# A router, its constants and the second transposes of x in an eight-core layer kernel: sums moved from GpSimd to VectorE, a tanh and transposes moved in their queues

## The chip, the cores and the metric

The kernel runs on the eight cores of one Trainium2 chip, all with the same program. Each core owns 256 of the 2048 tokens; four cores share a batch of 1024 and each of them computes the first layer for all 1024. The metric is device time in microseconds (us) of the slowest core. Engines: TensorE (PE; its weight loads are PEld), VectorE (DVE), ScalarE (ACT), GpSimd (POOL), and SyncE (SP), which here only issues DMAs.

## What is computed

```python
x = x + 0.5 * ffn(layernorm(x))        # x: (2, 1024, 128)
x = x + attention(layernorm(x))
x = x + 0.5 * ffn(layernorm(x))

def ffn(x, w1, b1, w2, b2, wr, br):    # E = 4 experts, H = 512, top 2
    logits = x @ wr + br
    topk_vals, topk_idx = top_k(logits, 2)
    gates = softmax(topk_vals)
    h = gelu(einsum('nd,edh->enh', x, w1) + b1)
    y = einsum('enh,ehd->end', h, w2) + b2
    c = einsum('eh,ehd->ed', gelu(b1), w2) + b2
    out = sum_k gates_k * (y_sel - c_sel + c.sum(0))
```

The change touches the first `ffn`: its router (logits, the choice of two experts, gates by a tanh, since a softmax of two is one) and the constant `gelu(b1) @ w2`.

## The kernel before

The program is written engine by engine, with semaphores by hand; each engine runs its own list strictly in order. Tokens lie in 8 tiles of 128, loaded in three parts (tiles 0-1, 2-3, 4-7: `X_PARTS`). Each part is normalised (`part_stats` on VectorE, `rstd` on POOL, `normalise` on VectorE), transposed by TensorE (`x_T(part)`) and split into a rounded part and a rest (`x_hi` on ScalarE, `x_lo` on VectorE) so that a product in the fast number format keeps the precision: three matmuls (hi hi, hi lo, lo hi) for each product. The weights are split in the same manner: `w1_split_hi`, `w2_split_hi` on ScalarE, `w1_split_lo`, `w2_split_lo` on POOL (the profile calls both weights `w_raw`, `w_hi`, `w_lo`).

The first layer's `ffn` is 32 units `u`. `up(u)` (TensorE) makes 128x512 of the hidden layer in one of four PSUM buffers, `gelu(u)` (ScalarE) follows, `split(u)` (VectorE) makes `h_lo`, and `down(u)` (TensorE) multiplies by w2. In iteration `u` of the unit loops TensorE runs `up(u + 3)` and then `down(u)`; ScalarE runs `gelu(u + 3)`, VectorE `split(u + 3)`. Units 0 to 3, 5 and 7 are "direct": `gelu` writes `h_full`, and `down` takes it without a split. The others take two GELU passes (`h_hi`, then `h_ps`) and `h_lo`. Units 0 to 3 are expert 0 and 4 to 7 expert 1, both for the first 512 tokens; 8 to 15 are the same experts for the other 512. `down(4)` waits for `w2_lo` of experts 0 and 1, `down(16)` for that of expert 2.

The router of each half of the tokens `g` runs on VectorE as `router_rank(g)` (5 steps) and `router_choice(g)` (6 steps, the last writes `tanh_in`), then `tanh(g)` on ScalarE, then `router_gates(g)` on VectorE (for the second half also `row_gates`); SyncE sends the gates through DRAM to all partitions. The semaphore `router` counts these steps. `b1_tile_sum(e)` on POOL multiplies w2 of expert `e` by `gelu(b1)` and adds four tiles to one (three instructions each); TensorE's `b1_shares` sums them over partitions into `prep_ps`, and `constant_columns` on VectorE makes `y_shift` of it, which the first `gate` needs. `gate(share)` scales a finished share of `down` by the gates; `gate(0)` frees the PSUM bank that `down(12)` writes.

The second use of `ffn` and the attention lie behind this and are not changed.

Of the kernel before, what the change touches and what calls it, by code (L numbers as in the profile page):

```python
# [29 lines left out]
def build(nc, x, w1, w2, consts, out):  # L30

    E, _, H = w1.shape
    D = P
# [84 lines left out]
    with ExitStack() as ctx:  # L118
# [189 lines left out]
        @block.sync  # L308
        def _(sp):
            def load_x(part):  # L310
                first, n = X_PARTS[part]
                rows = x[first * P * D:(first + n) * P * D].rearrange("(p t d) -> p t d", p=P, t=n)
                sp.dma_start(X[:, first:first + n, :], rows).then_inc(x_in[part], 16)

            def load_w1(e):
                sp.dma_start(w1_raw[:, e, :], w1[e, :, :]).then_inc(w1_in[e], 16)
# [28 lines left out]
        def _(pe):
# [202 lines left out]
            warm_up(2)  # L548
            up(0)
            up(1)  # L550
            x_T(1)
            up(2)
            router_logits(0)

            for u in range(FFN1_UNITS):
# [4 lines left out]
                if u == 5:  # L560
                    router_logits(1)
# [191 lines left out]
        def _(pool):  # L753
            gp = nc.gpsimd

            def b1_tile_sum(e):

                if e == 0:
                    pool.wait_ge(gelu_b1_done, 1)
                pool.wait_ge(w2_in[e], 16)  # L760
                wait(pool, b1_pair_done, e)
                gp.tensor_tensor(b1_prod[:], w2_raw[:, w2_tiles(e), :], gelu_b1[:, w2_tiles(e)].unsqueeze(2)
                                 .to_broadcast([P, HT, D]), ALU.mult).then_inc(b1_prod_done, 1)
                pool.wait_ge(b1_prod_done, e + 1)
                wait(pool, b1_sum_done, e)
                gp.tensor_tensor(b1_pair[:], b1_prod[:, 0:2, :], b1_prod[:, 2:4, :], ALU.add).then_inc(b1_pair_done, 1)
                pool.wait_ge(b1_pair_done, e + 1)
                gp.tensor_tensor(b1_sum[:, e, :], b1_pair[:, 0, :], b1_pair[:, 1, :], ALU.add).then_inc(b1_sum_done, 1)

# [432 lines left out]
```

## Time and profile before

| | |
|---|---|
| median of 3 runs | 105.34 us (105.06 to 105.72) |
| the profiled execution | 106.24 us |
| its span on core 3, the slowest | 104.4 us |
| spans of the other cores | 102.2 to 103.6 us |
| granted TensorE clock, mean | 0.950 on core 3, 0.967 on the others |
| busy on core 3: TensorE, VectorE, ScalarE, POOL | 90.3, 66.5, 56.6, 31.5 us |

The profiled time is 1.84 us more than its span (launch and end, outside the first and last instruction). Times in the rows below are microseconds from the span's start on core 3, unless another core is named. A row of a timeline joins equal instructions that follow one another (x4) and gives the time from the start of the first to the end of the last; in brackets stands how long the engine sat idle before, and what it then waited for. Consecutive instructions of an engine overlap by some hundredths to tenths of a microsecond in these records.

### The profile page before, as it was taken

To read this page: it belongs to the slowest core of one execution; us is meant where nothing else is said; L and a number is where in the kernel's file an instruction comes from. 1 tells how busy PE (TensorE), PEld (TensorE's weight loads), DVE (VectorE), ACT (ScalarE), POOL (GpSimd) and SP (SyncE) were. 2 spreads that over 40 slices of the span, in tenths; PEclk is the share of its full clock that TensorE was granted. 3 is DMA by queue.
4 is the path that set the end of the run, shared out by engine and by line. 5 is a ranking of instruction groups with operands and counts; after the bars stand their busy time and mean duration, and the time that the engine had idled before them with its cause. 6 is when DMAs were issued, how large, how long until landed. Compare 5 with 4: busy or idle time off the path is not lost.

```text
span 104.4 us, 1535 instructions; the slowest of 8 cores (102.2 to 104.4 us)
## 1 busy us (share of the span) xinstructions
PE 90.3 (86%) x497; PEld 74.0 (71%) x497; DVE 66.5 (64%) x189; ACT 56.6 (54%) x122; POOL 31.5 (30%) x45
## 2 busy tenths in 40 slices
PE   4958899370889999999999998999787998999990
PEld 3735697350575768867888877899364997999990
DVE  1176559995412276999999976799837965432222
ACT  0612791007841478756967767340777567685600
POOL 4032099999304000505823404080500022000000
PEclk9999999999555599999999999999999999999999
DMA  0989600000380000066000000000000000000001
GB/s 8 263 214 328 220 2 0 0 0 3 50 345 13 3 0 0 3 154 251 0 0 0 0 6 0 0 3 0 0 0 0 9 0 0 0 0 6 0 0 50
DMA packets 2888, 5.05 MB, mean 48 GB/s; under 512 B 704, under 2 KB 1600, under 8 KB 2624
## 3 DMA queue, kind: packets, MB, share of 16 engines
q1 hardware_dynamic: 2160, 4.54, 14.4%
q10 hardware_dynamic: 720, 0.41, 1.4%
q8 instruction: 4, 0.07, 0.3%
q14 instruction: 4, 0.03, 0.1%
HBM read 4.80 MB, written 0.15 MB: 47 GB/s over the span
## 4 chain that ended last, share of the span: by engine, by line
PE 55%; DVE 23%; ACT 8%; DMA 4%; POOL 4%; issue 3%; DVEq 0%; ACTq 0%
PE y_ps L404 10%; PE h_ps L372 6%; PE h_ps L369 5%; DVE ffn_normed L847 5%; PE h_ps L366 5%; DMA X<-x 4%; PE y_ps L441 4%; PE y_ps L442 4%; PE y_ps L443 4%; PE h_ps L386 3%; PE h_ps L518 3%; POOL ffn_rstd L791 2%; ACT h_ps L629 2%; PE y_ps L535 2%; ACT h_hi L625 2%
## 5 line engine op out<-in xcount | busy, mean ns | idle before, releaser
L927 DVE TENSOR_TENSOR h_lo<-h_ps,h_hi 128x512 fp32r<-128x512 f32 x22 | 14.9, 689 | 10.6 <-ACT h_ps L629 6.4
L625 ACT ACTIVATE h_hi<-h_ps,const_in 128x512 fp32r<-128x512 f32 x17 | 11.7, 690 | 10.7 <-PE h_ps L372 10.7
L366 PE MATMUL h_ps<-xT_hi,w_hi 128*128 128x512 f32 (+1 forms) x40 | 16.6, 415 | 0.5 <-ACT xT_hi L610 0.5
L629 ACT ACTIVATE h_full<-h_ps,const_in 128x256 f32<-128x256 f32 (+1 forms) x28 | 12.3, 500 | 5.2 <-PE h_ps L372 5.2
L369 PE MATMUL h_ps<-xT_hi,w_lo 128*128 128x512 f32 (+1 forms) x40 | 14.6, 366 | 0.4 <-DVE w_lo L862 0.4
L372 PE MATMUL h_ps<-xT_lo,w_hi 128*128 128x512 f32 (+1 forms) x40 | 14.8, 370 | 0.3 <-DVE xT_lo L856 0.3
L629 ACT ACTIVATE h_ps<-h_ps,const_in 128x512 f32<-128x512 f32 x22 | 14.5, 658 | 0.8 <-PE h_ps L372 0.8
L441 PE MATMUL y_ps<-h_hi,w_lo 128*128 128x512 f32 x22 | 9.5, 433 | 3.9 <-DVE h_lo L927 3.6
L404 PE MATMUL y_ps<-w_raw,h_full 128*128 128x128 f32 x96 | 12.2, 275 | 0.0
L404 PEld LDWEIGHTS y_ps<-w_raw,h_full 128*128 128x128 f32 x96 | 11.4, 192 | 0.0
L786 POOL TENSOR_TENSOR y_sum<-y_sum,y_gated 128x512 f32<-128x512 f32 x5 | 6.5, 1291 | 13.6 <-DVE y_gated L941 13.5
L366 PEld LDWEIGHTS h_ps<-xT_hi,w_hi 128*128 128x128 f32 x40 | 8.0, 199 | 3.1 <-ACT xT_hi L610 1.2
L369 PEld LDWEIGHTS h_ps<-xT_hi,w_lo 128*128 128x128 f32 x40 | 8.0, 199 | 2.6 <-issue 0.8
L372 PEld LDWEIGHTS h_ps<-xT_lo,w_hi 128*128 128x128 f32 x40 | 7.8, 194 | 2.3 <-DVE xT_lo L856 1.3
L442 PE MATMUL y_ps<-h_lo,w_hi 128*128 128x512 f32 x22 | 9.2, 417 | 0.0
L443 PE MATMUL y_ps<-h_hi,w_hi 128*128 128x512 f32 x22 | 9.2, 417 | 0.0
L791 POOL TENSOR_TENSOR ffn_rstd<-ffn_var_eps,neg_half 128x2 f32<-128x2 f32 (+2 forms) x5 | 3.6, 726 | 16.7 <-DVE ffn_var_eps L841 16.6
L441 PEld LDWEIGHTS y_ps<-h_hi,w_lo 128*128 128x128 f32 x22 | 4.4, 199 | 5.6 <-issue 4.0
L968 DVE SCALAR_TENSOR_TENSOR X<-y_ps,row_gates,X 128x128 f32<-128x128 f32 x12 | 3.7, 347 | 7.1 <-PE y_ps L404 6.9
L847 DVE TENSOR_SCALAR ffn_normed<-X,ffn_mean_var,ffn_rstd 128x128 f32<-128x128 f32 x10 | 6.2, 657 | 3.3 <-POOL ffn_rstd L791 3.3
L778 POOL TENSOR_TENSOR w_lo<-w_raw,w_hi 128x512 fp32r<-128x512 f32 x4 | 5.2, 1301 | 9.1 <-ACT w_hi L610 8.7
L438 PE MATMUL y_ps<-h_full,w_raw 128*128 128x256 f32 (+1 forms) x20 | 7.1, 473 | 0.0
(141 smaller groups left out, 173.0 us busy)
## 6 DMA issues: line engine op xcount, KB each, us to landing
gate_all<-gate_dram SPq DMA_DIRECT2D x2, 1024.0 KB, 6.3
w_raw<-w SPq DMA_DIRECT2D x7, 256.0 KB, 7.3
X<-x SPq DMA_DIRECT2D x2, 128.0 KB, 4.2
w_raw<-w ACTq DMA_DIRECT2D x2, 128.0 KB, 4.8
X<-x SPq DMA_DIRECT2D x1, 256.0 KB, 6.9
const_in<-consts ACTq DMA_DIRECT2D x1, 70.0 KB, 6.9
y<-X ACTq DMA_DIRECT2D x1, 64.0 KB, 1.6
y<-X SPq DMA_DIRECT2D x1, 64.0 KB, 1.6
```

The source lines that it names most:

```text
L366: mm(ps, hi, hi_x, start=True, stop=False)
L369: mm(ps, lo, hi_x, start=False, stop=False)
L372: last = mm(ps, hi, lo_x, start=False, stop=True)
L404: last = mm(rows_ps(share, t), h_full[:, u % NBUF, i * n + t * P:i * n + (t + 1) * P], w2_raw[:, k, :], start=False, stop=(k % HT == HT - ...
L438: last = mm(ps, w2_raw[:, k, :], h_full[:, b, cols], start=start, stop=stop)
L441: mm(ps, w2_lo[:, k, :], hi, start=start, stop=False)
L442: mm(ps, w2_hi[:, k, :], lo, start=False, stop=False)
L443: last = mm(ps, w2_hi[:, k, :], hi, start=False, stop=stop)
L625: nc.scalar.activation(h_hi[:, b, cols], h_ps[:, b, cols], ACT.Gelu, bias=b1_col[:, k:k + 1])
L629: last = nc.scalar.activation(full[:, b, cols], h_ps[:, b, cols], ACT.Gelu, bias=b1_col[:, k:k + 1])
L847: ve.tensor_scalar(dst[:, t, :], X[:, t, :], norm.mean_var[:, t, 0:1], norm.rstd[:, t:t + 1], ALU.subtract, ALU.mult).then_inc(norm.y_done, 1)
L927: ve.tensor_tensor(h_lo[:, b, :], h_ps[:, b, :], h_hi[:, b, :], ALU.subtract).then_inc(h_lo_done, 1)
```

## The change

1. `b1_tile_sum` leaves POOL. VectorE now makes the sums in four steps `j`, one in each of its iterations 4 to 7: each step has one instruction for each expert, a multiplication by a column of `gelu_b1` (step 0) or multiplication and addition (steps 1 to 3), sixteen of 128x128 in all. `b1_shares` waits for all sixteen.
2. POOL waits for the first router's `tanh_in` ahead of `w2_split_lo(0)`, and for the second router's ahead of `w1_split_lo(2)`.
3. `tanh(0)` moves from behind `gelu(3)` to behind `gelu(5)`, `tanh(1)` from behind `gelu(11)` to behind `gelu(12)`; `router_gates(0)` moves behind `h_lo(4)`; `router_rank(1)`, `router_choice(1)`, `router_gates(1)` come two, two and one iterations later. `w1_split_hi(2)` and `w2_split_hi(2)` move by one iteration.
4. `x_T(1)` goes ahead of `up(1)`; the statistics of the second part of x go ahead of the first `normalise`; `router_logits(0)` goes behind `down(0)`, `router_logits(1)` one iteration later.
5. b1 is packed with w1 on the host (first half of w1 of expert 0, b1, second half, the other experts, all in the order of the loads) instead of with the other constants.

```diff
@@ POOL
-            for e in range(E):
-                b1_tile_sum(e)
+            pool.wait_ge(router, router_ops(1) - 1)
             w2_split_lo(0)
             w2_split_lo(1)
+            pool.wait_ge(router, router_ops(2) - 1)
             w1_split_lo(2)
             w2_split_lo(2)
@@ VectorE
+            def b1_tile_sum(j):
+
+                if j == 0:
+                    dve.wait_ge(gelu_b1_done, 1)
+                for e in range(E):
+                    k = e * HT + j
+                    if j == 0:
+                        dve.wait_ge(w2_in[e], 16)
+                        ve.tensor_scalar(b1_sum[:, e, :], w2_raw[:, k, :], gelu_b1[:, k:k + 1], None,
+                                         ALU.mult).then_inc(b1_sum_step, 1)
+                    else:
+                        dve.wait_ge(b1_sum_step, (j - 1) * E + e + 1)
+                        ve.scalar_tensor_tensor(out=b1_sum[:, e, :], in0=w2_raw[:, k, :], scalar=gelu_b1[:, k:k + 1],
+                                                in1=b1_sum[:, e, :], op0=ALU.mult, op1=ALU.add).then_inc(b1_sum_step, 1)
...
+            dve.wait_ge(x_in[1], 16)
+            norm_stats(ffn_norm, *X_PARTS[1])
             normalise(ffn_norm, ffn_normed, 1, *X_PARTS[0])
-            part_stats(1)
+            norm_var(ffn_norm, 2, *X_PARTS[1], X_PARTS[1][0])
...
+                if u == 2:
+                    router_gates(0)
+                if 4 <= u < 4 + HT:
+                    b1_tile_sum(u - 4)
+                if u == 8:
+                    router_rank(1)
+                if u == 9:
+                    router_choice(1)
                 if u == 10:
+                    router_gates(1)
                     constant_columns()
                     gate(0)
...
-                if u == 0:
-                    router_gates(0)
-                if u == 6:
-                    router_rank(1)
-                if u == 7:
-                    router_choice(1)
-                if u == 9:
-                    router_gates(1)
@@ ScalarE
                 if u == 0:
                     w2_split_hi(1)
+                if u == 2:
                     tanh(0)
@@ TensorE
             up(0)
+            x_T(1)
             up(1)
-            x_T(1)
             up(2)
-            router_logits(0)
...
+                if u == 1:
+                    router_logits(0)
...
                 pe.wait_ge(router, ROUTER_OPS + 2)
+                pe.wait_ge(b1_sum_step, K)
                 for e in range(E):
-                    pe.wait_ge(b1_sum_done, e + 1)
```

POOL's queue from the first statistics of x to the last weight split ahead of the first `y_sum`, before (`b_prod`, `b_pair` and `b_sum` are the three instructions of `b1_tile_sum`):

```order
L791 TENSOR_TENSOR ffn_rstd<-ffn_var_eps,neg_half 128x4
L778 TENSOR_TENSOR w_lo<-w_raw,w_hi 128x512 x2
L762 TENSOR_TENSOR b_prod<-w_raw,gelu_b 128x512
L766 TENSOR_TENSOR b_pair<-b_prod 128x256
L768 TENSOR_TENSOR b_sum<-b_pair 128x128
...
L773 TENSOR_TENSOR w_lo<-w_raw,w_hi 128x512
L778 TENSOR_TENSOR w_lo<-w_raw,w_hi 128x512
L786 TENSOR_TENSOR y_sum<-y_sum,y_gated 128x512
```

and now:

```order
L782 TENSOR_TENSOR ffn_rstd<-ffn_var_eps,neg_half 128x4
L769 TENSOR_TENSOR w_lo<-w_raw,w_hi 128x512 x2
L764 TENSOR_TENSOR w_lo<-w_raw,w_hi 128x512
L769 TENSOR_TENSOR w_lo<-w_raw,w_hi 128x512
L777 TENSOR_TENSOR y_sum<-y_sum,y_gated 128x512
```

The twelve instructions of the sums are gone (four times three), and a wait for a router stands ahead of the pair `w_lo` of 128x512 (w2 of experts 0 and 1) and ahead of the next two (w1 and w2 of expert 2).

VectorE's queue from the end of the first router to the second one, before:

```order
L903 SCALAR_TENSOR_TENSOR tanh_in<-taken_sum,logits 128x16
L910 SCALAR_TENSOR_TENSOR gates<-tanh_out,taken 128x16
L927 TENSOR_TENSOR h_lo<-h_ps,h_hi 128x512 x2
L856 TENSOR_TENSOR xT_lo<-prep_ps,xT_hi 128x512
L927 TENSOR_TENSOR h_lo<-h_ps,h_hi 128x512 x2
L875 TENSOR_TENSOR logits_lo<-prep_ps,const_in 128x16
```

and now:

```order
L909 SCALAR_TENSOR_TENSOR tanh_in<-taken_sum,logits 128x16
L933 TENSOR_TENSOR h_lo<-h_ps,h_hi 128x512
L916 SCALAR_TENSOR_TENSOR gates<-tanh_out,taken 128x16
L933 TENSOR_TENSOR h_lo<-h_ps,h_hi 128x512
L847 TENSOR_TENSOR xT_lo<-prep_ps,xT_hi 128x512
L864 TENSOR_SCALAR b_sum<-w_raw,gelu_b 128x128 x4
L868 SCALAR_TENSOR_TENSOR b_sum<-w_raw,gelu_b,b_sum 128x128 x4
L933 TENSOR_TENSOR h_lo<-h_ps,h_hi 128x512
L868 SCALAR_TENSOR_TENSOR b_sum<-w_raw,gelu_b,b_sum 128x128 x4
L933 TENSOR_TENSOR h_lo<-h_ps,h_hi 128x512
L868 SCALAR_TENSOR_TENSOR b_sum<-w_raw,gelu_b,b_sum 128x128 x4
L933 TENSOR_TENSOR h_lo<-h_ps,h_hi 128x512
```

`h_lo(4)` stands ahead of the first gates, the sixteen sums stand between `x_lo` of the third part and `h_lo(10)`, and the second router follows one `h_lo` later.

ScalarE's queue at the first tanh (behind `w2_split_hi(1)`), before:

```order
L610 ACTIVATE w_hi<-w_raw 128x512
L658 ACTIVATE tanh_out<-tanh_in 128x16
L625 ACTIVATE h_hi<-h_ps,const_in 128x512
L629 ACTIVATE h_ps<-h_ps,const_in 128x512
L629 ACTIVATE h_full<-h_ps,const_in 128x512
L610 ACTIVATE xT_hi<-prep_ps 128x512
```

and now:

```order
L612 ACTIVATE w_hi<-w_raw 128x512
L627 ACTIVATE h_hi<-h_ps,b_col 128x512
L631 ACTIVATE h_ps<-h_ps,b_col 128x512
L631 ACTIVATE h_full<-h_ps,b_col 128x512
L660 ACTIVATE tanh_out<-tanh_in 128x16
L612 ACTIVATE xT_hi<-prep_ps 128x512
```

The two passes of `gelu(4)` and the one of `gelu(5)` stand ahead of the tanh.

## Rows read from the trace of the kernel before

**Rows 1.** The page: granted clock in 40 slices; the group of all `h_lo`.

```profile
PEclk9999999999555599999999999999999999999999
...
L927 DVE TENSOR_TENSOR h_lo<-h_ps,h_hi 128x512 fp32r<-128x512 f32 x22 | 14.9, 689 | 10.6 <-ACT h_ps L629 6.4
```

**Rows 2.** TensorE, timeline: start, duration, instruction, idle before it and its releaser.

```profile
10.71 0.38 PE L454 MATMUL y_ps<-ident,ffn_normed 128*128 128x128 f32 x2
...
12.60 0.22 PE L466 MATMUL prep_ps<-wr_parts,xT_lo 128*128 128x128 f32 x1
...
19.96 0.66 PE L454 MATMUL prep_ps<-ident,ffn_normed 128*128 128x128 f32 x4 [1.59 <-DVE logits L878]
...
26.49 0.76 PE L441 MATMUL y_ps<-h_hi,w_lo 128*128 128x512 f32 x1 [3.62 <-DVE h_lo L927]
...
29.22 0.80 PE L372 MATMUL h_ps<-xT_lo,w_hi 128*128 128x512 f32 x1 [0.26 <-DVE xT_lo L856]
...
35.79 0.52 PE L366 MATMUL h_ps<-xT_hi,w_hi 128*128 128x512 f32 x1
...
36.62 1.02 PE L438 MATMUL y_ps<-h_full,w_raw 128*128 128x512 f32 x2
...
45.05 0.50 PE L441 MATMUL y_ps<-h_hi,w_lo 128*128 128x512 f32 x1 [0.23 <-DVE y_sum L941]
```

**Rows 3.** ScalarE, timeline at the first tanh.

```profile
24.27 0.22 ACT L658 ACTIVATE tanh_out<-tanh_in 128x16 f32<-128x16 f32 x1 [8.17 <-DVE tanh_in L903]
```

**Rows 4.** VectorE, timeline from 9 to 26 us.

```profile
9.02 0.60 DVE L847 TENSOR_SCALAR ffn_normed<-X,ffn_mean_var,ffn_rstd 128x128 f32<-128x128 f32 x2 [0.37 <-POOL ffn_rstd L791]
...
15.35 4.26 DVE L847 TENSOR_SCALAR ffn_normed<-X,ffn_mean_var,ffn_rstd 128x128 f32<-128x128 f32 x4 [1.20 <-POOL ffn_rstd L791]
19.53 0.16 DVE L875 TENSOR_TENSOR logits_lo<-prep_ps,const_in 128x16 f32<-128x16 f32 x1
...
20.08 1.06 DVE L882 TENSOR_TENSOR equal<-logits 128x64 f32<-128x64 f32 x1
...
23.75 0.49 DVE L903 SCALAR_TENSOR_TENSOR tanh_in<-taken_sum,logits 128x16 f32<-128x16 f32 x1
...
25.65 0.69 DVE L927 TENSOR_TENSOR h_lo<-h_ps,h_hi 128x512 fp32r<-128x512 f32 x1 [0.88 <-ACT h_ps L629]
```

**Rows 5.** POOL, timeline from 15 to 44 us.

```profile
15.21 2.52 POOL L778 TENSOR_TENSOR w_lo<-w_raw,w_hi 128x512 fp32r<-128x512 f32 x2
...
20.02 1.04 POOL L762 TENSOR_TENSOR b_prod<-w_raw,gelu_b 128x512 f32<-128x512 f32 x1
...
41.88 1.34 POOL L778 TENSOR_TENSOR w_lo<-w_raw,w_hi 128x512 fp32r<-128x512 f32 x1 [8.70 <-ACT w_hi L610]
```

**Rows 6.** VectorE, timeline from 36 to 45 us: the second router to `gate(0)`.

```profile
36.63 0.16 DVE L875 TENSOR_TENSOR logits_lo<-prep_ps,const_in 128x16 f32<-128x16 f32 x1
...
37.43 0.23 DVE L886 TENSOR_TENSOR equal<-equal,before 128x64 f32<-128x64 f32 x1
...
38.71 0.21 DVE L893 TENSOR_TENSOR greater<-greater,equal 128x64 f32<-128x64 f32 x1
...
39.70 0.17 DVE L903 SCALAR_TENSOR_TENSOR tanh_in<-taken_sum,logits 128x16 f32<-128x16 f32 x1
...
41.90 0.17 DVE L910 SCALAR_TENSOR_TENSOR gates<-tanh_out,taken 128x16 f32<-128x16 f32 x1
42.10 1.15 DVE L914 TENSOR_SCALAR row_gates<-gates 128x16 f32<-128x16 f32 x1
...
43.91 1.08 DVE L941 SCALAR_TENSOR_TENSOR y_sum<-y_ps,y_shift,gate_all 128x512 f32<-128x512 f32 x1
```

**Rows 7.** VectorE, timeline at 83 us: the form nearest to the new sums.

```profile
83.49 0.61 DVE L1037 SCALAR_TENSOR_TENSOR X<-w_sum_all,vac_share,X 128x128 f32<-128x128 f32 x2
```

**Rows 8.** TensorE of core 0, timeline at `down(4)` and `down(12)`.

```profile
26.19 0.47 PE L441 MATMUL y_ps<-h_hi,w_lo 128*128 128x512 f32 x1 [3.61 <-DVE h_lo L927]
...
44.21 0.50 PE L441 MATMUL y_ps<-h_hi,w_lo 128*128 128x512 f32 x1 [0.34 <-DVE y_sum L941]
```

More of the change, by code:

```diff
@@ L30, in build @@
 def build(nc, x, w1, w2, consts, out):
-    E, _, H = w1.shape
+    E, H = w2.shape[0], w2.shape[2] * P
     D = P
@@ L128, in build @@
         const_in = sb("const_in", [P, consts.shape[1]])
-        b1_col, b2_col = const_in[:, 0:K], const_in[:, K:K + E]
-        wr_raw, br_all = const_in[:, K + E:K + 2 * E], const_in[:, K + 2 * E:K + 3 * E]
-        W_T = const_in[:, K + 3 * E:K + 3 * E + D]
+        b2_col, wr_raw, br_all = (const_in[:, i * E:(i + 1) * E] for i in range(3))
+        W_T = const_in[:, 3 * E:3 * E + D]
+        b1_col = sb("b1_col", [P, K])
         gelu_b1 = sb("gelu_b1", [P, K])
-        b1_prod, b1_pair, b1_sum = sb("b1_prod", [P, HT, D]), sb("b1_pair", [P, 2, D]), sb("b1_sum", [P, E, D])
+        b1_sum = sb("b1_sum", [P, E, D])
         wr_parts = sb("wr_parts", [P, LOGIT_W], F32R)
@@ L197, in build @@
             sem(n) for n in ("w1_hi_done", "w2_hi_done", "w1_lo_done", "w2_lo_done"))
-        b1_prod_done, b1_pair_done, b1_sum_done = sem("b1_prod_done"), sem("b1_pair_done"), sem("b1_sum_done")
+        b1_sum_step = sem("b1_sum_step")
         gelu_b1_done, const_ps, c_step, w_sum_ps, w_sum_done = (
@@ L315, in load_w1 @@
             def load_w1(e):
-                sp.dma_start(w1_raw[:, e, :], w1[e, :, :]).then_inc(w1_in[e], 16)
+                block = w1[P * (e * H + K):P * ((e + 1) * H + K)].rearrange("(p h) -> p h", p=P)
+                sp.dma_start(w1_raw[:, e, :], block).then_inc(w1_in[e], 16)
             def load_w2(e):
@@ L557, in _ @@
                     x_T(OWN_PART - 1)
+                if u == 1:
+                    router_logits(0)
                 if u + LAG < FFN1_UNITS:
                     up(u + LAG)
-                if u == 5:
+                if u == 6:
                     router_logits(1)
@@ L690, in load_w1_first @@
                 cols = slice(half * H // 2, (half + 1) * H // 2)
-                act.dma_start(w1_raw[:, 0, cols], w1[0, :, cols]).then_inc(w1_first_in[half], 16)
+                first = P * half * (H // 2 + K)
+                block = w1[first:first + P * H // 2].rearrange("(p h) -> p h", p=P)
+                act.dma_start(w1_raw[:, 0, cols], block).then_inc(w1_first_in[half], 16)
             load_w1_first(0)
-            act.dma_start(b1_col, consts[:, 0:K]).then_inc(b1_in, 16)
+            act.dma_start(b1_col[:], w1[P * H // 2:P * (H // 2 + K)].rearrange("(p k) -> p k", p=P)).then_inc(b1_in, 16)
             load_w1_first(1)
-            act.dma_start(const_in[:, K:], consts[:, K:]).then_inc(consts_in, 16)
+            act.dma_start(const_in[:], consts).then_inc(consts_in, 16)
             load_gelu_table()
@@ L705, in _ @@
             gelu(1)
-            nc.scalar.activation(gelu_b1[:], b1_col, ACT.Gelu).then_inc(gelu_b1_done, 1)
+            nc.scalar.activation(gelu_b1[:], b1_col[:], ACT.Gelu).then_inc(gelu_b1_done, 1)
             w2_split_hi(0)
@@ L716, in _ @@
                     w2_split_hi(1)
+                if u == 2:
                     tanh(0)
-                if u == 5:
+                if u == 6:
                     w1_split_hi(2)
                 if u == 8:
+                    w2_split_hi(2)
+                if u == 9:
                     tanh(1)
-                if u == 9:
-                    w2_split_hi(2)
             aT_copy(0)
@@ L754, in _ @@
             gp = nc.gpsimd
[L756 to L768, printed above, removed]
             def w1_split_lo(e):
@@ L1077, in _ @@
             for u in range(FFN1_UNITS):
+                if u == 2:
+                    router_gates(0)
                 if u == 4:
                     x_lo(OWN_PART - 1)
+                if 4 <= u < 4 + HT:
+                    b1_tile_sum(u - 4)
+                if u == 8:
+                    router_rank(1)
+                if u == 9:
+                    router_choice(1)
                 if u == 10:
+                    router_gates(1)
                     constant_columns()
@@ L1097, in _ @@
                     split(u + LAG)
-                if u == 0:
-                    router_gates(0)
-                if u == 6:
-                    router_rank(1)
-                if u == 7:
-                    router_choice(1)
-                if u == 9:
-                    router_gates(1)
                 if u == 13:
@@ L1173 @@
     OWN = T // PER_BATCH
-    w1_l = np.ascontiguousarray(w1)
+    half = H // 2
+    b1_l = b1.reshape(E * HT, P).T
+    w1_l = np.concatenate([a.reshape(-1) for a in (w1[0, :, :half], b1_l, w1[0, :, half:], w1[1:])])
     w2_l = np.ascontiguousarray(w2.reshape(E, HT, P, D).transpose(0, 2, 1, 3))
     consts = np.ascontiguousarray(np.concatenate(
-        [b1.reshape(E * HT, P).T, b2.T, wr, np.broadcast_to(br, (P, E)), W.T], axis=1))
+        [b2.T, wr, np.broadcast_to(br, (P, E)), W.T], axis=1))
     in_maps = []
```

## Prediction

> **What bounds the kernel now.** I read the granted clock first, then the chain that ended last, then each engine's timeline up to 46 us. All eight cores show one picture; the profiled core 3 serves for the sum.
>
> From 45 us on, the chain is TensorE almost throughout, with waits of some tenths; nothing in the change touches that part. The time to win lies ahead of it. The clock line shows TensorE at half speed (1.2 GHz) in four of forty slices of 2.61 us [rows 1], and in it TensorE works on from `down(4)` at 26.49 to `up(10)` at 35.79 with one wait of 0.26. Just ahead it stood still 3.62 us, until `down(4)` got its `h_lo` [rows 2]. That `h_lo` came late for two reasons that lie one behind the other. ScalarE sat 8.17 us before `tanh(0)`, with `gelu(4)` queued behind it [rows 3], and it waited for VectorE's router, which ran its last step only at 23.75 [rows 4].
>
> Why was the router late? Four `normalise` instructions took 4.26 us from 15.35, where two of the same form took 0.60 at 9.02 [rows 4]. `equal` took 1.06 us at 20.08, ending as POOL's `b_prod` of 20.02 ends [rows 4, 5]; the first router stands at 19.53 to 24.24. The same steps for the second half of the tokens, with POOL idle, took 1.03 us for `router_rank` (36.63 to 37.66) and 1.16 for `router_choice` (38.71 to 39.87) [rows 6]. So VectorE's instructions on SBUF operands wait for POOL's, and POOL was working from 15.21 on with hardly a break [rows 5].
>
> **The change part by part.**
>
> *Start.* `norm_stats(1)` moves into VectorE's wait for the first `rstd`, so aggregate, `rstd(2)` and `normalise(2)` come 0.4 us sooner: 9.02 becomes 8.6, done 9.2 [rows 4]. `x_T(1)`, which stood behind `up(1)` at 10.71 [rows 2], follows `up(0)` and can go at 9.3. That is 1.4 us sooner, and `x_hi(1)`, `gelu(0)`, `w1_split_hi(1)`, POOL's `w1_lo(1)`, `rstd(3)` and `normalise(3)` (15.35) follow it one to one: 15.35 becomes 13.95. The second half of the first statistics needs `x_in[1]`, issued 0.42 us behind `x_in[0]`; the stats queue behind `w1_first_lo(0)` anyway, so I price that wait at nothing; if it showed, a few tenths of the 0.4 would go. The new packing of b1 and w1 moves the same bytes in the same row sizes: nothing, within 0.3 us either way, as ScalarE's first split waits for its half of w1 while TensorE is not yet served.
>
> *POOL idle.* Twelve `b1` instructions leave POOL and the two `w2_lo` wait for the router. `normalise(3)` then costs four at the pace of 9.02 [rows 4], 1.1 us instead of 4.26, to 15.0; rank and choice 2.2 instead of 4.7 [rows 4, 6], to 17.2. The two `w2_lo` take 2.52 us [rows 5] and now start here, ending at 19.8, and `down(4)` needs both: this is a new wait. TensorE itself arrives at nearly that time: its work from the logits at 12.60 to the end of `up(7)` is 19.96-1.59-12.60 = 5.8 plus 26.49-3.62-19.96 = 2.9 us [rows 2], pipeline ends included; laid on an `up(2)` that ends 1.4 sooner (11.2) it ends by 19.5 to 19.9. The 1.59 us wait for `x_T(2)` is gone.
>
> *Tanh.* `gelu(4)` and `gelu(5)` run when `up(4)` and `up(5)` end, near 14.5 and 15.7; `h_lo(4)` then follows the router at 17.2, not 25.65 [rows 4]. Alone this move is worth little: `h_lo(4)` stands behind the router on VectorE in both orders, so without the quiet POOL only the 1.4 us from 24.24 to 25.65 would go. `gates(0)`, delayed until `h_lo(4)`, feeds a gate broadcast that `gate(0)` needs only some 15 us later.
>
> So `down(4)` moves from 26.49 to 19.8, by 6.7 us. With no long stop ahead of it I expect the full clock. At half clock TensorE worked 35.79-26.49-0.26 = 9.0 us [rows 2], so 4.5 us come back. From `down(4)` to `down(12)` it took 45.05-26.49 = 18.56 us [rows 2]; less 4.5, and less small waits of about half a microsecond, 13.4 remain. TensorE alone would be at `down(12)` by 33.2.
>
> *Sums on VectorE.* Sixteen instructions on 128x128 join its queue in four groups. None is in the trace. The nearest row is the two of 128x128 with a column scalar and two SBUF operands that take 0.61 us together [rows 7], so 0.27 to 0.31 each. I take 0.27 (pipelined, POOL idle): 4.3 us. The bounds are 0.25 and, if POOL disturbs them as it did `normalise`, 1.06. They lie where VectorE waits for GELUs (10.6 us of waits ahead of `h_lo`, nearly all after 25 us [rows 1]), and by the same durations end near 26.1, half a microsecond before `h_lo(10)` can start. With 0.1 more each, 1.1 us would show.
>
> *Second router, gate(0).* This, not TensorE, sets `down(12)`, by my sum. From `down(4)` to `up(10)` TensorE needs those 9.0 us halved, 4.5, plus 0.8 (35.79 to 36.62) [rows 2]: 25.3 with its drain. The GELU pair takes 1.2 (from the end of tanh at 24.49 to 25.65) [rows 3, 4], with a hop: 26.6. VectorE then has `h_lo(10)` 0.6, rank 1.03, `h_lo(11)` 0.6, choice 1.16, `h_lo(12)` 0.6: 30.6. But `tanh_in(1)`, at 30.0, releases POOL's `w1_lo(2)` and `w2_lo(2)`, at 1.26 to 1.34 each [rows 5], and `gates(1)` and `row_gates` fall under them. Before, `row_gates` took 1.15 us under such an instruction and ended with it, while `gates(1)`, started level with it, took 0.17 [rows 5, 6]. Here POOL is already running, as with `equal`, so I let both wait: 31.4, then 32.7. Constants add 0.7 (43.25 to 43.91), `gate(0)` 1.08 [rows 6]: 34.45, and `down(12)` starts at 34.5, with TensorE waiting 1.3 us. By the row of 0.17 alone it would be 1.2 us sooner.
> The Trainium skill (GPSIMD Engine Reference, 8. Key points) says that GpSimd contends with VectorE instructions in a two-port mode or with two SBUF inputs. `gates` has two: by that rule the sum stands, though the row of 0.17 disagrees with it.
>
> Gain on core 3: 45.05-34.5 = 10.55 us. Everything behind `down(12)` keeps its distance to `gate(0)`, as the queues there are unchanged: `gate_in[1]` keeps its lead over `gate(2)`. The profiled execution took 106.24 us (span 104.4 and 1.84 around it) and would take 95.7. Core 0 stood 0.30 us ahead at `down(4)` and 0.84 at `down(12)` [rows 8], so gains 10.0. The median of the runs shown is 105.34, 0.9 below the profiled one; less 10.0 to 10.55 that is 94.8 to 95.3. **Forecast: 95.1 us**, with its own range 94.4 to 96.0.
>
> **The rivals.**
>
> A. *No POOL stop at the second gates.* VectorE slips in between POOL's instructions, as at 41.90 [rows 6]. TensorE is bound at 33.2 to 33.5: 93.9 us (93.2 to 94.4). Chance 0.2.
>
> B. *VectorE becomes the bound.* If each sum costs 0.37 instead of 0.27, or a wait between steps shows, 1.1 us are added ahead of rank(1), and as much at `b1_shares`, since it waits for rank's logits: 96.0 to 98.0. For it speaks that VectorE is already busy without a gap in 45 to 60 us; against it, the slack between GELUs. Chance 0.18.
>
> C. *The clock falls all the same.* TensorE still has two short waits, 0.3 at `down(4)` and 1.3 at `down(12)`. A half-clock stretch like the old one costs 4.5: 99.6 us. Against it: the 1.59 us stop at 18.4 [rows 2] left the clock up. Chance 0.07.
> The Trainium skill (TensorE: Matmul & The Clock Gate, What's actually happening) has it that "the default state is throttled, and activity releases the throttle", so a stop would cost again; the stop of 1.59 us here did not.
>
> D. *The slow instructions are VectorE's own,* not POOL's doing. Then `normalise` and the first router stay slow, and each of the sixteen sums costs 1.06: 17.0 us, of which at most 10.6-0.88 = 9.7 fit into old waits [rows 1, 4]. Against the 7.3 left over stand the 1.4 of the start and 1.4 of the tanh: 105.34 + 4.5 = 109.8 us, slower than before. It decides from (9.7+2.8)/16 = 0.78 us a sum upward. The second router's rows speak plainly against it [rows 6]. Chance 0.03.
>
> E. *The change doesn't do what it says*: POOL is idle but the router stays at 4.7 us (dependent steps, not contention). `down(4)` comes 2.5 us later, its wait grows to 2.8, and the clock falls: about 102. Chance 0.02.
>
> **How the numbers follow.** Forecast 0.5, A 0.2, B 0.18, C 0.07, D 0.03, E 0.02. The range takes in the forecast, A and B: 93.2 to 98.0, leaving out 0.12. About 1% is what a measurement of this kernel can tell from no change. Faster by over 1% are all but D and a little of E: 0.96; within 1% 0.01; slower 0.03.
>
> **What would show it.** The profile after should have: no half clock between 20 and 40 us; four `normalise` in about 1.1 us; tanh_in(0) near 17.2; two `w2_lo` from there to 19.8 and `down(4)` right behind; sixteen sums of about 0.27 to 0.35 us; `row_gates` ending with a POOL instruction; `down(12)` near 34.5, released by `gate(0)`. I would be wrong in the main point if the clock line still shows half speed, or if `normalise` keeps its 4 us with POOL idle.

## The result and the profile after

The changed kernel takes **96.12 us** (median of 4 runs, 95.30 to 101.50) against 105.53 (4 runs, 105.06 to 112.11); the ratio is 0.9096 [0.9009, 0.9183]. In some executions a part of the cores runs at a lower granted clock; medians include such executions, ratios leave them out (here the 101.50, and with it the 112.11, whose clock is not on record), and where a kernel below has no others (`no_first_wait`, median 103.19 us, and `changed_again`, 101.88 us), the cores at full clock are read and no ratio is given. The profiled execution took 96.21 us, with a span of 94.4 on core 1 and 1.81 around it; the other cores' spans are 92.2 to 93.8, and the mean granted clock is 1.000 on all eight. From profile to profile the gain is 106.24 - 96.21 = 10.0 us.

The page after: POOL's busy tenths and the granted clock in 40 slices of 2.36 us, and the group of all `h_lo`.

```profile
POOL 5041540450000900881350234514000120000000
PEclk9999999999999999999999999999999999999999
...
L933 DVE TENSOR_TENSOR h_lo<-h_ps,h_hi 128x512 fp32r<-128x512 f32 x22 | 14.9, 688 | 2.3 <-ACT h_ps L631 2.2
```

The half-clock stretch of [rows 1] is gone. In POOL's line the single zero at 14.2 to 16.5 us lies in the first router; the four zeros from 21.2 to 30.7 us are the time from the end of the `w2_lo` pair to the end of the second router. Idle time ahead of `h_lo` fell from 10.6 us [rows 1] to 2.3.

VectorE after, timeline of core 1 (columns as in the rows of before):

```profile
10.53 0.17 DVE L1076 CAST wr_parts<-const_in 128x4 fp32r<-128x4 f32 x1 [0.74 <-DMA const_in<-consts]
10.74 1.17 DVE L1078 TENSOR_TENSOR wr_parts<-const_in,wr_parts 128x4 fp32r<-128x4 f32 x1
...
14.37 1.11 DVE L838 TENSOR_SCALAR ffn_normed<-X,ffn_mean_var,ffn_rstd 128x128 f32<-128x128 f32 x4 [1.20 <-POOL ffn_rstd L782]
15.41 0.16 DVE L881 TENSOR_TENSOR logits_lo<-prep_ps,const_in 128x16 f32<-128x16 f32 x1
...
15.95 0.22 DVE L888 TENSOR_TENSOR equal<-logits 128x64 f32<-128x64 f32 x1
...
17.47 0.18 DVE L909 SCALAR_TENSOR_TENSOR tanh_in<-taken_sum,logits 128x16 f32<-128x16 f32 x1
17.56 0.68 DVE L933 TENSOR_TENSOR h_lo<-h_ps,h_hi 128x512 fp32r<-128x512 f32 x1
18.16 0.88 DVE L916 SCALAR_TENSOR_TENSOR gates<-tanh_out,taken 128x16 f32<-128x16 f32 x1
...
20.75 0.86 DVE L864 TENSOR_SCALAR b_sum<-w_raw,gelu_b 128x128 f32<-128x128 f32 x4
21.53 1.13 DVE L868 SCALAR_TENSOR_TENSOR b_sum<-w_raw,gelu_b,b_sum 128x128 f32<-128x128 f32 x4
...
27.12 0.69 DVE L933 TENSOR_TENSOR h_lo<-h_ps,h_hi 128x512 fp32r<-128x512 f32 x1 [0.46 <-ACT h_ps L631]
...
30.97 0.88 DVE L916 SCALAR_TENSOR_TENSOR gates<-tanh_out,taken 128x16 f32<-128x16 f32 x1
31.89 1.21 DVE L920 TENSOR_SCALAR row_gates<-gates 128x16 f32<-128x16 f32 x1
...
33.76 1.07 DVE L947 SCALAR_TENSOR_TENSOR y_sum<-y_ps,y_shift,gate_all 128x512 f32<-128x512 f32 x1
```

Four `normalise` take 1.11 us where they took 4.26, `equal` 0.22 where it took 1.06 [rows 4]; the first router, 15.41 to 17.65, takes 2.2 us instead of 4.7. `row_gates` at 31.89 is as slow as before [rows 6], and `gates` at 30.97, which took 0.17 [rows 6], is now slow as well.

POOL after, timeline of core 1:

```profile
10.60 1.29 POOL L764 TENSOR_TENSOR w_lo<-w_raw,w_hi 128x512 fp32r<-128x512 f32 x1 [3.10 <-ACT w_hi L612]
...
17.73 2.51 POOL L769 TENSOR_TENSOR w_lo<-w_raw,w_hi 128x512 fp32r<-128x512 f32 x2 [3.47 <-DVE tanh_in L909]
...
30.53 1.29 POOL L764 TENSOR_TENSOR w_lo<-w_raw,w_hi 128x512 fp32r<-128x512 f32 x1 [10.29 <-DVE tanh_in L909]
31.77 1.30 POOL L769 TENSOR_TENSOR w_lo<-w_raw,w_hi 128x512 fp32r<-128x512 f32 x1
```

Lay the ends side by side: the 10.60 instruction ends at 11.89 and VectorE's `wr_parts` at 11.91; 30.53 ends at 31.82 and `gates` at 31.85; 31.77 ends at 33.07 and `row_gates` at 33.10.

TensorE after, core 1, at `down(4)` and `down(12)`:

```profile
20.34 0.47 PE L442 MATMUL y_ps<-h_hi,w_lo 128*128 128x512 f32 x1 [0.97 <-issue]
...
34.88 0.50 PE L442 MATMUL y_ps<-h_hi,w_lo 128*128 128x512 f32 x1 [1.04 <-DVE y_sum L947]
```

`down(4)` comes at 20.34 after a wait of 0.97, where it came at 26.49 after 3.62 [rows 2]. The profile calls that wait "issue"; its time is the end of POOL's pair (17.73 + 2.51 = 20.24). `down(12)` comes at 34.88, where it came at 45.05.

### The profile page after: what moved, and what is told of

Its sections match the earlier page's. It is cut to its first block, busy times and chain, and to the rows that moved or that the text cites. A ratio compares the mean times of both kernels' runs of the same rounds, so it can differ in the third digit from the quotient of the medians.

```text
span 94.4 us, 1534 instructions; the slowest of 8 cores (92.2 to 94.4 us)
## 1 busy us (share of the span) xinstructions
PE 85.5 (91%) x497; PEld 71.3 (76%) x497; DVE 66.2 (70%) x205; ACT 56.7 (60%) x122; POOL 22.7 (24%) x33
## 4 chain that ended last, share of the span: by engine, by line
PE 73%; DVE 8%; DMA 7%; ACT 3%; issue 3%; POOL 1%; ACTq 1%; DVEq 0%
PE y_ps L405 11%; PE h_ps L370 8%; PE h_ps L373 7%; PE h_ps L367 7%; DMA w_raw<-w 7%; PE y_ps L439 5%; PE y_ps L442 5%; PE y_ps L444 4%; PE y_ps L443 4%; PE h_ps L387 3%; PE h_ps L519 3%; PE y_ps L536 2%; PE prep_ps L536 2%; PE h_ps L526 2%; ACT expS L682 2%
## 5 line engine op out<-in xcount | busy, mean ns | idle before, releaser
L627 ACT ACTIVATE h_hi<-h_ps,b_col 128x512 fp32r<-128x512 f32 x17 | 11.7, 689 | 9.4 <-PE h_ps L373 9.4
L367 PE MATMUL h_ps<-xT_hi,w_hi 128*128 128x512 f32 (+1 forms) x40 | 15.4, 386 | 0.4 <-ACT w_hi L612 0.4
L631 ACT ACTIVATE h_full<-h_ps,b_col 128x256 f32<-128x256 f32 (+1 forms) x28 | 12.2, 494 | 5.5 <-PE h_ps L373 5.5
L631 ACT ACTIVATE h_ps<-h_ps,b_col 128x512 f32<-128x512 f32 x22 | 14.4, 656 | 0.8 <-PE h_ps L373 0.8
L370 PE MATMUL h_ps<-xT_hi,w_lo 128*128 128x512 f32 (+1 forms) x40 | 14.2, 354 | 0.1
L373 PE MATMUL h_ps<-xT_lo,w_hi 128*128 128x512 f32 (+1 forms) x40 | 14.0, 350 | 0.0
L442 PE MATMUL y_ps<-h_hi,w_lo 128*128 128x512 f32 x22 | 9.0, 411 | 2.0 <-DVE y_sum L947 1.0
L367 PEld LDWEIGHTS h_ps<-xT_hi,w_hi 128*128 128x128 f32 x40 | 7.5, 188 | 2.6 <-ACT w_hi L612 0.7
L764 POOL TENSOR_TENSOR w_lo<-w_raw,w_hi 128x512 fp32r<-128x512 f32 x3 | 3.9, 1290 | 13.8 <-DVE tanh_in L909 10.3
L543 PE MATMUL h_ps<-warm 128*128 128x512 f32 x13 | 5.5, 584 | 1.5 <-DVE warm L1058 1.5
L439 PE MATMUL y_ps<-h_full,w_raw 128*128 128x256 f32 (+1 forms) x20 | 6.1, 420 | 0.0
```

The source lines that it names most:

```text
L367: mm(ps, hi, hi_x, start=True, stop=False)
L370: mm(ps, lo, hi_x, start=False, stop=False)
L373: last = mm(ps, hi, lo_x, start=False, stop=True)
L439: last = mm(ps, w2_raw[:, k, :], h_full[:, b, cols], start=start, stop=stop)
L442: mm(ps, w2_lo[:, k, :], hi, start=start, stop=False)
L627: nc.scalar.activation(h_hi[:, b, cols], h_ps[:, b, cols], ACT.Gelu, bias=b1_col[:, k:k + 1])
```

## The experiments

All ratios are to the kernel before on the same chip; the shown times are medians of all executions.

**One part at a time.** Does VectorE lose its time to POOL (theory 1), or do its instructions take that long by themselves (theory 2)? `quiet_only` is the kernel before with one line more:

```diff
             rstd(ffn_norm, 3, *X_PARTS[2])
+            pool.wait_ge(router, router_ops(1) - 1)
             w2_split_lo(0)
```

> The kernel before with one wait added: POOL waits for the first router's tanh_in ahead of w2_lo(0); the sums stay on POOL behind it, tanh and transposes where they were. Theory 1: normalise(3) 1.1 us, the first router 2.2, tanh near 18.8, down(4) near 21.3, full clock; the sums then run on POOL from 21 to 31 us beside the second router and hold up b1_shares by about 1 us: 95.5 to 98.5 us. Theory 2: ScalarE still sits before tanh with gelu(4) behind it, so 103 us or more.

100.62 us, ratio 0.9493 [0.9440, 0.9545]: 5.4 us of the gain by one wait, but less than theory 1 expected. VectorE of `quiet_only`, core 3:

```profile
15.19 1.12 DVE L848 TENSOR_SCALAR ffn_normed<-X,ffn_mean_var,ffn_rstd 128x128 f32<-128x128 f32 x4 [1.20 <-POOL ffn_rstd L791]
...
30.54 1.24 DVE L894 TENSOR_TENSOR greater<-greater,equal 128x64 f32<-128x64 f32 x1
...
34.75 0.17 DVE L911 SCALAR_TENSOR_TENSOR gates<-tanh_out,taken 128x16 f32<-128x16 f32 x1
34.95 1.15 DVE L915 TENSOR_SCALAR row_gates<-gates 128x16 f32<-128x16 f32 x1
```

its POOL, core 3:

```profile
30.43 1.27 POOL L773 TENSOR_TENSOR w_lo<-w_raw,w_hi 128x512 fp32r<-128x512 f32 x1
34.74 1.33 POOL L778 TENSOR_TENSOR w_lo<-w_raw,w_hi 128x512 fp32r<-128x512 f32 x1 [3.04 <-ACT w_hi L610]
```

and its TensorE, core 3:

```profile
21.18 0.47 PE L441 MATMUL y_ps<-h_hi,w_lo 128*128 128x512 f32 x1 [0.28 <-POOL w_lo L778]
...
37.88 0.53 PE L441 MATMUL y_ps<-h_hi,w_lo 128*128 128x512 f32 x1 [2.07 <-DVE y_sum L942]
```

The four `normalise` drop to 1.12 us with no other edit than POOL's wait: that is theory 1, and against theory 2. `down(4)` is where the step put it. The rest went at the second router. POOL, parked for the first one, now makes the sums from 21.0 to 30.5 and `w1_lo(2)` right behind them. Beside the sums two router steps take 0.47 and 0.65 us instead of 0.23; `greater` (0.21 in [rows 6]) takes 1.24 under `w1_lo(2)`, and `row_gates` 1.15 under `w2_lo(2)`. TensorE waits 2.07 us at `down(12)`, and behind that the clock falls on five of the eight cores. So with POOL parked for the first router the sums, and what queues behind them, land on the second one; taking the sums alone from here was not run.

`sums_on_pool` goes the other way: everything changed but the sums, which stay on POOL, and no waits on POOL.

```diff
-            pool.wait_ge(router, router_ops(1) - 1)
             w2_split_lo(0)
             w2_split_lo(1)
-            pool.wait_ge(router, router_ops(2) - 1)
+            for e in range(E):
+                b1_tile_sum(e)
...
-                if 4 <= u < 4 + HT:
-                    b1_tile_sum(u - 4)
```

> The changed kernel with the sums of b1 back on POOL behind the two w2_lo and without POOL's two waits; all else as changed. Theory 1 (POOL's instructions hold up VectorE's): normalise(3) takes 4 us again and the first router near 4.7, h_lo(4) comes near 23 us, TensorE stands 2 us or more ahead of down(4); 98 to 103 us, the upper end if the clock falls. Theory 2 (the tanh ahead of the GELUs was the cause, POOL only company): 95.5 to 97 us, as the changed kernel.

102.94 us (101.84 and 102.21 in the two executions that the ratio takes), ratio 0.9617 [0.9545, 0.9689], inside what theory 1 expected. VectorE of `sums_on_pool`, core 0:

```profile
12.92 4.26 DVE L852 TENSOR_SCALAR ffn_normed<-X,ffn_mean_var,ffn_rstd 128x128 f32<-128x128 f32 x4 [1.20 <-POOL ffn_rstd L796]
...
17.66 1.06 DVE L887 TENSOR_TENSOR equal<-logits 128x64 f32<-128x64 f32 x1
```

The 4.26 and 1.06 us of [rows 4] are back to the hundredth, in the new order of the queues. `down(4)` stands at 22.55 here, after a stop of 2.10, and the granted clock is 0.62 from 24 to 28 us.

`tanh_only` and `start_only` are the kernel before with one part of the change each:

```diff
                     w2_split_hi(1)
+                if u == 2:
                     tanh(0)
...
-                if u == 0:
+                if u == 1:
                     router_gates(0)
```

> The kernel before with tanh(0) behind gelu(5) and gates(0) behind h_lo(4) alone. Theory 1: h_lo(4) stands behind the slow router on VectorE, so down(4) gains 1.4 to 1.5 us only and TensorE still stands about 2 us: 103.5 to 104.2 us, or near 99.5 if the shorter stop leaves the clock up. Theory 2: down(4) starts near 20 us and the time is 96 to 98 us.

104.36 us, ratio 0.9850 [0.9794, 0.9907]: 1.6 us.

```diff
             up(0)
-            up(1)
             x_T(1)
+            up(1)
...
+            dve.wait_ge(x_in[1], 16)
+            norm_stats(ffn_norm, *X_PARTS[1])
             normalise(ffn_norm, ffn_normed, 1, *X_PARTS[0])
-            part_stats(1)
+            norm_var(ffn_norm, 2, *X_PARTS[1], X_PARTS[1][0])
```

> The kernel before with x_T(1) ahead of up(1) and the statistics of the second part of x ahead of the first normalise, alone. As predicted: everything up to normalise(3) comes 1.4 us sooner, and so does the end: 103.7 to 104.2 us. Rival (the loads bind the start once it is faster): 0 to 0.8 us of gain, 104.5 to 105.3 us, with VectorE or ScalarE waiting for a DMA ahead of normalise(3).

104.24 us, ratio 0.9839 [0.9777, 0.9901]: 1.7 us. Both gains are near what was expected; the times lie 0.16 and 0.04 us above the stated ranges, on a chip where the kernel before takes 106.04. In `start_only` the path is not quite the expected one. `normalise(3)` comes at a median of 13.33 us over the cores, 0.9 and not 1.4 us before the 14.19 of the kernel before, and on four of the eight cores VectorE waits 0.33 to 0.80 us for the third part of x, the sign that the rival named.

Parts done alone give 5.4 + 1.6 + 1.7 = 8.7 us, the whole 9.5 to 9.9. The rest was not taken apart, but `quiet_only` shows where it still loses: from the start of `normalise(3)` to `down(12)` it takes 22.84 us (median of eight cores) and the changed kernel 20.51, and from there to the end its five cores that lost the clock take 60.7 to 60.9 us, the other three 59.2 to 59.4. The moves of the second router, of `router_logits` and of the `hi` splits of expert 2 had no run of their own.

What `tanh_only` shows besides is the clock. Two of its cores, 24 to 28 us (after the stretch: length, busy time and count on TensorE, its weight loads, VectorE, ScalarE and POOL, granted clock, DMA share, GB/s), first core 0, then core 6:

```profile
24.00:28.00 4.00, 2.45 (x9) 1.82 (x10) 2.54 (x4) 2.40 (x5) 2.40 (x4) 0.83 0.05 6
...
24.00:28.00 4.00, 2.51 (x14) 1.93 (x14) 2.47 (x4) 2.70 (x5) 2.33 (x4) 1.00 0.04 6
```

On both, `down(4)` starts at 24.4 to 24.5 after a stop of 2.10. Core 0 has 0.83, 0.50 and 0.81 in the three stretches of 4 us from 24 us on, core 6 has 1.00 throughout, and their spans are 102.0 and 98.8.

**POOL's first wait.** Its price is that `w2_lo` comes late for `down(4)`. `no_first_wait` is the changed kernel without it:

```diff
-            pool.wait_ge(router, router_ops(1) - 1)
             w2_split_lo(0)
             w2_split_lo(1)
```

> The changed kernel without POOL's wait for the first router: w2_lo of experts 0 and 1 run beside normalise(3) and router_rank(0). Theory 1: two POOL instructions hold up VectorE by about 1.9 us, but down(4) no longer waits for the pair behind the router, so it starts within 0.5 us of the changed kernel's; 95.6 to 96.6 us. Rival (the wait itself carries the gain): down(4) 1.5 us later or more, 97.5 us or more.

Over all its executions the 24 cores at full clock have a median span of 94.35 us (93.5 to 95.6); the 22 of `changed_again`, the changed kernel on the same chip, have 93.05 (92.5 to 94.6). So it is 1.3 us slower, and the rival's 97.5 us or more does not show. VectorE of `no_first_wait`, core 3:

```profile
13.21 2.98 DVE L837 TENSOR_SCALAR ffn_normed<-X,ffn_mean_var,ffn_rstd 128x128 f32<-128x128 f32 x4 [1.20 <-POOL ffn_rstd L782]
...
18.18 0.17 DVE L908 SCALAR_TENSOR_TENSOR tanh_in<-taken_sum,logits 128x16 f32<-128x16 f32 x1
...
18.87 0.17 DVE L915 SCALAR_TENSOR_TENSOR gates<-tanh_out,taken 128x16 f32<-128x16 f32 x1
20.25 0.69 DVE L932 TENSOR_TENSOR h_lo<-h_ps,h_hi 128x512 fp32r<-128x512 f32 x1 [1.21 <-ACT h_ps L631]
```

`normalise` is held up under the `w2_lo` pair (13.06 to 15.58 on POOL) and takes 2.98. `down(4)` itself loses nothing, as theory 1 had it: it starts at 19.29 without a wait, 6.08 us behind `normalise(3)` where the changed kernel has 5.97. But transposes, GELUs and `x_lo` of the third part are late, and `up(8)` stops 0.98 us for that `x_lo`. From the start of `normalise` to `down(12)` it is 34.98 - 13.21 = 21.77 us, and 21.77 to 21.79 on all eight cores, against 20.49 to 20.77 on the 24 cores of the three profiles of the changed kernel. The wait is worth about 1.3 us here, where POOL has no sums left.

**Are the sums hidden?** `one_sum_step` keeps the first of the four steps and leaves the other three out of the constant:

```diff
-                if 4 <= u < 4 + HT:
+                if u == 4:
                     b1_tile_sum(u - 4)
```

(and `b1_shares` waits for E sums instead of K).

> The changed kernel with the first of the four steps of the sums alone (4 instructions instead of 16; steps 1 to 3 of gelu(b1) times w2 are left out, so the constant is not the reference's). If the sums lie in VectorE's waits for GELUs, as predicted, the time is that of the changed kernel within 0.3 us, and VectorE waits longer ahead of h_lo(8) to h_lo(10) instead. Rival (VectorE is the bound there): 1 to 3 us faster, down(12) earlier by as much.

95.77 us (95.27 over the executions that the ratio takes), ratio 0.9024 [0.8982, 0.9065], against 95.81 and 0.9065 [0.9026, 0.9103] of the changed kernel on the same chip. The intervals overlap: the two are not told apart, and the 1 to 3 us of the rival are out. The traces are sharper: from the start of `normalise(3)` to `down(12)` it is 20.52 us with one step and 20.51 with four (medians of eight cores). VectorE of `one_sum_step`, core 0, its waits ahead of `h_lo(8)`, `h_lo(9)` and `h_lo(10)`:

```profile
23.50 0.69 DVE L933 TENSOR_TENSOR h_lo<-h_ps,h_hi 128x512 fp32r<-128x512 f32 x1 [1.66 <-ACT h_ps L631]
25.05 0.69 DVE L933 TENSOR_TENSOR h_lo<-h_ps,h_hi 128x512 fp32r<-128x512 f32 x1 [0.85 <-ACT h_ps L631]
27.33 0.69 DVE L933 TENSOR_TENSOR h_lo<-h_ps,h_hi 128x512 fp32r<-128x512 f32 x1 [1.59 <-ACT h_ps L631]
```

With the sums these waits are 0.61, none and 0.46 on core 1 of the changed kernel: 1.66 + 0.85 + 1.59 - 1.07 = 3.0 us of the three steps' 3 x 1.13 = 3.4 became filled waits.

**POOL under the second gates.** `pool_after_row_gates` lets POOL wait two steps longer:

```diff
-            pool.wait_ge(router, router_ops(2) - 1)
+            pool.wait_ge(row_gates_done, 1)
             w1_split_lo(2)
```

> The changed kernel with one wait of POOL changed: w1_lo(2) and w2_lo(2) wait for row_gates of the second half instead of the second router's tanh_in. If POOL's pair is what gates(1) and row_gates wait for, they take 0.2 us each instead of 0.9 and 1.2, the wait of 1.0 us at down(12) goes, and the time falls by 0.9 to 1.1 us against the changed kernel (ratio about 0.99). Rival (the constants, or TensorE, are late anyway, or w1_lo(2) comes too late for up(16)): no change, or a new wait at up(16).

**94.52 us, ratio 0.8943 [0.8907, 0.8980].** VectorE, core 3:

```profile
30.99 0.17 DVE L916 SCALAR_TENSOR_TENSOR gates<-tanh_out,taken 128x16 f32<-128x16 f32 x1
31.19 0.17 DVE L920 TENSOR_SCALAR row_gates<-gates 128x16 f32<-128x16 f32 x1
...
32.02 1.10 DVE L947 SCALAR_TENSOR_TENSOR y_sum<-y_ps,y_shift,gate_all 128x512 f32<-128x512 f32 x1
```

and TensorE, core 3, at `down(12)`:

```profile
33.70 0.39 PE L442 MATMUL y_ps<-h_hi,w_lo 128*128 128x512 f32 x1
```

Both steps take 0.17, `gate(0)` ends 0.6 us before `down(12)` could start, and TensorE's wait of 1.04 is gone. This is 1.3 us less than the repeat's 95.81, which ran on another chip; on this chip the full-clock cores of `changed_again` have a median span of 93.05 us, these 91.8. From the start of `normalise(3)` to `down(12)` it is 19.31 us instead of 20.51, a little more than the 0.9 to 1.1 expected. POOL starts 0.9 us later, and nothing waits for it.

**The start.** On core 1 of the changed kernel `wr_parts` waited for the constants and then for POOL, with the statistics of the third part behind it. `best` adds the other order to the last kernel:

```diff
             x_lo(1)
+            part_stats(2)
             dve.wait_ge(consts_in, 16)
...
-            part_stats(2)
             dve.wait_ge(before_done, E - 1)
```

> As pool_after_row_gates, and the split of the router's weights stands behind the statistics of the third part of x instead of ahead of them, so that the load of the constants is no longer in their way. If the late constants set the start on the slowest cores, normalise(3) comes up to 1 us sooner there and the time falls by another 0.2 to 0.8 us (94.3 to 95 us); if the loads of x or w1 bind there, no further change.

94.28 us, ratio 0.8931 [0.8903, 0.8959]: not to be told from 0.8943. The trace shows the cores closer together (`normalise(3)` at 12.64 to 13.43, where the changed kernel has 12.32 to 14.37), as the statistics now wait for x alone. In `best_again` and `best_unpacked` it lies at 12.70 to 13.57; of the six profiles with the changed kernel's order four reach 14.4 to 14.6 us and two do not.

`best_again` repeats it, and `best_unpacked` is the same with b1 loaded from the constants as before (`consts[:, 0:K]` by a DMA of its own, w1 in its old layout), on one chip:

> The fastest version once more, for comparison with the next: 94 to 94.8 us.

> The fastest version with b1 loaded from the constants as in the kernel before, so without the new packing. As predicted for the packing, nothing: within 0.3 us of the packed one. Rival (the packing delays the loads): 0.4 us or more faster, with the constants landing sooner on most cores.

94.31 us, 0.8927 [0.8907, 0.8948], and 94.80 us, 0.8969 [0.8932, 0.9005]. The 0.4 to 0.5 us between them are more than the 0.3 expected, but the intervals overlap. The packing gains nothing that can be told from no change, and it does not cost either: that it delays the constants is not borne out in the time.

**Repeats of the changed kernel,** with no edit.

> The changed kernel once more, for comparison with the three beside it: near 96 us, about 0.91 of the kernel before, gate(0) released by row_gates under POOL, TensorE waiting about 1.0 us at down(12).

> The changed kernel again, beside the three that follow: 95.5 to 96.3 us, 0.905 to 0.915 of the kernel before.

Cores 4 and 5 of the profiled `changed_again` have spans of 93.8 and 93.2 us, and TensorE waits 1.02 to 1.04 us at `down(12)` on all eight cores, as expected. `changed_third` took 95.81 us, ratio 0.9065 [0.9026, 0.9103], with spans of 93.2 to 94.6 and no half clock.

## Why the forecast came out, and where its terms were off

The forecast was 95.1 us with 94.4 to 96.0 for its own case and 93.2 to 98.0 in all. Measured were 96.12 and 95.81: the right mechanism, inside the range, 0.7 to 1.0 us above the forecast. The 96.12 lies 0.12 us above the forecast's own range; what holds it is the wide range, which takes in rival B (96.0 to 98.0), and B's mechanism did not come.

- **POOL holds VectorE up**: shown, from both sides (`quiet_only`, `sums_on_pool`). `normalise` 1.11 us (forecast 1.1), router 2.2 (2.2), the router's end at 17.65 (17.2, the difference being the start), the pair of `w2_lo` done at 20.24 (19.8). Rivals D and E are out.
- **Tanh**: forecast 1.4 us alone, measured 1.6. After the change ScalarE waits 1.16 us ahead of `tanh(0)` instead of 8.17 [rows 3], with two more units of GELU done.
- **Full clock**: the stop at `down(4)` is 0.97 us on core 1 and not 0.3, since TensorE was done at 19.4 and the pair of `w2_lo` at 20.24 (the other seven cores stop for 0.48 us or less); the clock stayed up all the same, on all cores in both profiles of the changed kernel. From `down(4)` to `down(12)` it is 34.88 - 20.34 = 14.54 us, forecast 14.7. Rival C did not come in this kernel; `quiet_only`, with a stop of 2.1 to 2.2 us at `down(12)`, shows what a stop 1 us longer risks.
- **Sums**: 0.86 + 3 x 1.13 = 4.25 us, forecast 4.3; 0.46 us of slack ahead of `h_lo(10)`, forecast a half. Rival B is out by `one_sum_step`.
- **Second gates**: both steps were held, as the sum had it and as the row of 0.17 [rows 6] did not: 0.88 and 1.21, wait at `down(12)` 1.04 for a forecast of 1.3. The row of 0.17 had `gates` begin 0.02 us behind POOL's instruction; here `h_lo(12)` stands ahead of it, and it begins 0.44 us behind (30.97 and 30.53). `pool_after_row_gates` brings about what rival A supposed: 94.52, forecast for A 93.9 (93.2 to 94.4). The Trainium skill (GPSIMD Engine Reference, 8. Key points) says that GpSimd contends with VectorE instructions in a two-port mode or with two SBUF inputs. `gates` has two and agrees, with 0.88 us under POOL and 0.17 with POOL parked; `h_lo` takes one input from PSUM, and at 19.55, in the middle of POOL's pair of 17.73, it takes its usual 0.69.
- **Start**: this is the mis-sized term. The forecast was 1.4 us at `normalise(3)`; it came at 14.37 on the slowest core (15.35 before, [rows 4]) and at a median of 13.27 over the cores (14.19 before): 0.9 to 1.0. The step moved VectorE's and TensorE's work ahead, but the next in line is then a load. On core 1 `wr_parts` waited 0.74 us for the constants and, pushed onto POOL's `w1_lo(1)`, another 1.0; on cores 0, 3, 4 and 6 the third part of x was 0.2 to 0.8 late for its statistics. Before, neither wait showed on any of the eight cores. `start_only`, which has the old packing, gets the same 0.9 us, so the packing is not what is missing. I had priced the wait for loads at nothing for the second part alone, and did not ask it of the third part and the constants.
- **From the profile to the median**: the other mis-sized term. I took the profiled execution's 0.9 us over the median as something that stays with it, and subtracted it again: 95.7 became 95.1. The profiled execution after took 96.21, 0.09 above its median. Core 3 before was late by its load of x, and after the change some other core is late in each run (core 1 here, core 2 of the repeat at 94.6 with the rest at 93.2 to 93.5). The metric takes the slowest of eight: the typical core, 93.3 + 1.8 = 95.1, happens to stand at the forecast's number, and the slowest is a microsecond behind.

In sum, against the forecast for the profiled execution: start 0.4, the stretch from `tanh_in` to `down(4)` 0.1, `down(12)` to the end 59.5 instead of 59.35, less 0.2 from `down(4)` to `down(12)`, makes 96.2 for 95.7; the 0.6 taken off for the median did not come.

Open stays why the loads land when they do. From issue to landing the constants took a median over the cores of 7.0 us before, 7.5 and 7.6 in `after` and `changed_third`, and the third part of x 7.2 before, 7.8 and 8.0 after. `best_unpacked` and `best_again`, which differ only in the packing, have 7.0 and 7.4 for the constants, 7.5 and 7.9 for the third part; but `normalise(3)` stands at medians of 13.22 and 13.17 us in them, so the time does not follow the packing.

The fastest version is the changed kernel with POOL's second wait on `row_gates`: 94.3 to 94.5 us, 0.893 to 0.894 of the kernel before.

## What to carry to other kernels

A VectorE chain of many short instructions that others wait for should have POOL parked for its whole length, the last steps included; POOL's work then goes where VectorE waits anyway, or to VectorE if it is short there. Look for it by ends: short VectorE instructions that end where a POOL instruction ends. And when a step brings the start of a kernel forward, ask of each load behind it whether it is there by then, on the core where it lands last, since the time is that of the slowest core.

## What was not expected of the hardware

- A tiny instruction can be held as long as a large one. `wr_parts` has 128x4 elements and took 1.17 us (0.16 before at the same size), until POOL's instruction ended; its length is set by what POOL has left.
- An instruction that begins level with POOL's was not held. `gates` took 0.17 us at 41.90 beside POOL's 41.88 [rows 5, 6] and at 34.75 beside 34.74 (`quiet_only`); `equal` at 20.08, 0.06 us behind POOL's 20.02 [rows 4, 5], took 1.06. Two rows of one kind and one of the other do not show where the limit lies.
- The same stop of TensorE can cost the clock or not. In `quiet_only` all eight cores stopped 2.07 to 2.23 us at `down(12)`; TensorE's granted clock from 36 to 40 us was 0.71 to 0.81 on five and 1.00 on three. TensorE, core 2 of `quiet_only`, which kept the clock after a longer stop than core 3's:

```profile
36.58 0.50 PE L441 MATMUL y_ps<-h_hi,w_lo 128*128 128x512 f32 x1 [2.23 <-DVE y_sum L942]
```

  and both cores' stretch, first core 2, then core 3:

```profile
36.00:40.00 4.00, 3.42 (x15) 2.81 (x16) 3.97 (x7) 1.64 (x4) 0.45 (x1) 1.00 0.78 225
...
36.00:40.00 4.00, 2.12 (x6) 1.70 (x7) 3.75 (x9) 1.52 (x3) 0.07 (x1) 0.78 0.39 104
```

  Stops of 1.59 us and less [rows 2] kept it, those of 3.6 us [rows 2, 8] lost it. The Trainium skill (TensorE: Matmul & The Clock Gate, What's actually happening) has the gate judge activity on a schedule of its own that does not begin with the kernel, which would give such a spread; no run here isolates it.
